# Attention loop of a two-layer cross-attention kernel: the fixed round replaced by one written order for each engine

### Which function is being tuned?

```python
# layer 0: x (32, 56, 256), ctx (32, 1500, 128)
mem    = ctx @ W_mem.T
c      = softmax(x @ mem.T / sqrt(256)) @ mem
fused  = x + sigmoid(concat(x, c) @ W_gate.T + b_gate) * c
x      = rmsnorm(fused) * norm_w
# layer 1
q      = layernorm(x, ln_q) @ Wq * 64 ** -0.5
k, v   = split(ctx @ Wkv)
attn   = softmax(where(mask, q @ k.T, finfo.min))   # 16 heads of 64
x      = x + tanh(attn_gate) * ((attn @ v) @ Wo)
x      = x + tanh(ff_gate) * (gelu(layernorm(x, ln_ff) @ W1) @ W2)
```

### What was edited?

The loop of each of the three engines is replaced by a list of calls. In TensorE's list the tile scored last is two to six tiles ahead of the tile transposed next, where the loop had three (toward the end no scores are left). `contexts0`, `queries1`, `absorb`, `values` and `attention_out_split` take the range of products that they issue, and some of them are issued in two or three parts between tiles (`contexts0(1, 1)`, both `queries1`, `absorb(1, 0)`, `values(0, 1)`, `attention_out_split(0, 0)`, `hidden(0, 0)`). `queries1(1, 1)` now comes behind `absorb(1, 0)`, where it waits for the first `queries_lo`, and `absorb` waits for its own half of the queries alone. `values(1, 0)` comes behind the last `attend`, and the last stage is part of the list. No computation is added or left out.

```diff
@@ -171,7 +171,7 @@
-        AB = (((0, 1), (2, 7)), ((7, 6), (7, 6)))
+        AB = (((0, 1), (2, 7)), ((7, 6), (6, 7)))
...
         W1B, YB = ((6, 7), (5, 4)), (6, 0)
             def fast():
...
+                values_hi(1)
+                exp_tile(0)
+                exp_tile(1)
+                exp_tile(2)
+                exp_tile(3)
+                probs_hi(0)
+                probs_hi(1)
+                exp_tile(4)
+                probs_hi(2)
+                gate(1)
+                squares(1)
+                outputs_in(0)
+                probs_hi(3)
+                exp_tile(5)
+                rows_in(1)
+                probs_hi(4)
+                exp_tile(6)
+                out_weights_hi(0)
+                exp_tile(7)
+                exp_tile(8)
+                queries_in(1, (0,))
+                exp_tile(9)
+                probs_hi(5)
+                probs_hi(6)
+                probs_hi(7)
+                outputs_in(1)
+                exp_tile(10)
+                exp_tile(11)
+                queries_hi(1, 0)
+                probs_hi(8)
+                out_weights_hi(1)
+                exp_tile(12)
+                probs_hi(9)
+                queries_in(1, (1,))
+                probs_hi(10)
+                probs_hi(11)
+                outputs_in(2)
+                exp_tile(13)
...
+                exp_tile(27)
+                outputs_in(8)
+                probs_hi(24)
+                probs_hi(25)
+                outputs_in(9)
+                probs_hi(26)
+                probs_hi(27)
+                rows2_in(0)
+                outputs_in(10)
+                outputs_in(11)
                 values_in(1, 0, True)
-                outputs_in(len(GROUPS) - 1)
 
...
             def fast():
...
+                masked(0)
+                masked(1)
+                reciprocal(0)
+                masked(2)
+                normalise(0)
+                reciprocal(1)
+                masked(3)
+                normalise(1)
+                reciprocal(2)
+                masked(4)
+                normalise(2)
+                reciprocal(3)
+                contexts0_in(1)
+                normalise(3)
+                probs_lo(0)
+                contexts0_T_in(1)
+                probs_lo(1)
+                masked(5)
+                probs_lo(2)
+                fuse(1)
+                masked(6)
+                hat(1)
+                masked(7)
+                reciprocal(4)
+                normalise(4)
+                rows_in(1)
+                reciprocal(5)
+                normalise(5)
+                masked(8)
+                probs_lo(3)
+                reciprocal(6)
+                masked(9)
+                probs_lo(4)
+                normalise(6)
+                reciprocal(7)
+                masked(10)
+                normalise(7)
+                reciprocal(8)
+                masked(11)
+                probs_lo(5)
+                normalise(8)
+                probs_lo(6)
+                probs_lo(7)
+                masked(12)
+                reciprocal(9)
+                normalise(9)
+                queries_lo(1, 0, (0,))
+                reciprocal(10)
+                probs_lo(8)
+                normalise(10)
+                reciprocal(11)
+                normalise(11)
+                queries_lo(1, 0, (1,))
+                masked(13)
+                probs_lo(9)
+                reciprocal(12)
+                normalise(12)
+                masked(14)
+                probs_lo(10)
+                probs_lo(11)
+                reciprocal(13)
+                masked(15)
+                normalise(13)
+                reciprocal(14)
+                queries_lo(1, 1, (0,))
+                queries_lo(1, 1, (1,))
+                masked(16)
+                probs_lo(12)
+                normalise(14)
+                reciprocal(15)
+                probs_lo(13)
+                normalise(15)
+                masked(17)
...
+                masked(27)
+                normalise(26)
+                probs_lo(23)
+                residual(0)
+                probs_lo(24)
+                reciprocal(27)
+                hat2(0)
+                normalise(27)
+                probs_lo(25)
+                rows2_in(0)
+                probs_lo(26)
+                probs_lo(27)
...
-            def queries1(h, k):
+            def queries1(h, k, tiles=range(4)):
                 pe.wait_ge(wq_in[k], 16)
                 pe.wait_ge(v_lnT, h + 1)
-                for i in range(4):
+                if h and k:
+                    pe.wait_ge(v_q, 4 * h + 1)
+                for i in tiles:
                     for t in range(DT):
                         if i == 0 and t == 1:
                             pe.wait_ge(a_lnT, h + 1)
                         ins = mm(ps[:, QB[h][k], i * T:(i + 1) * T], wq[:, k, t, i * 128:(i + 1) * 128],
                                  lnT[:, t, :], start=(t == 0), stop=(t == DT - 1))
-                ins.then_inc(pe_q, 1)
-
-            def absorb(h, k):
+                if tiles[-1] == 3:
+                    ins.then_inc(pe_q, 1)
+
+            def absorb(h, k, pairs=range(4)):
 
                 pe.wait_ge(wk_in, 16)
-                pe.wait_ge(a_qT, 2 * h + (k + 1 if h == 0 else 2))
+                pe.wait_ge(a_qT, 2 * h + k + 1)
                 if h and k:
                     pe.wait_ge(v_q, 4 * h + 2)
-                for i in range(4):
+                for i in pairs:
                     for r in range(2):
...
             def fast():
-                for n in range(-LEAD, TILES):
-                    if n + LEAD < TILES:
-                        score_tile(n + LEAD)
-                    if n == 1:
-                        contexts0_T(1)
-                    if 0 <= n + 1 < TILES:
-                        probs_T(n + 1)
-                    if n - 1 in ENDS:
-                        attend(ENDS[n - 1])
-                    if n == -3:
-                        contexts0(1, 0)
-                        contexts0(1, 1)
-                    elif n == -1:
-                        contexts0(1, 2)
-                    elif n == 1:
-                        projections0(1)
-                    elif n == 4:
-                        rows1(1)
-                    elif n == 5:
-                        queries1(1, 0)
-                    elif n == 6:
-                        queries1(1, 1)
-                    elif n == 7:
-                        absorb(1, 0)
-                    elif n == 11:
-                        absorb(1, 1)
-                    elif n == 15:
-                        values(0, 0)
-                    elif n == 18:
-                        values(0, 1)
-                    elif n == 20:
-                        attention_out_split(0, 0)
-                    elif n == 22:
-                        attention_out_split(0, 1)
-                    elif n == 25:
-                        rows2(0)
-                    elif n == 26:
-                        hidden(0, 0)
+                score_tile(0)
+                score_tile(1)
+                contexts0(1, 0)
+                contexts0(1, 1, range(0, 2))
+                score_tile(2)
+                score_tile(3)
+                contexts0(1, 1, range(2, 4))
+                score_tile(4)
+                contexts0(1, 2)
+                probs_T(0)
+                probs_T(1)
+                contexts0_T(1)
+                probs_T(2)
+                score_tile(5)
+                projections0(1)
+                score_tile(6)
+                probs_T(3)
+                attend(0)
+                score_tile(7)
+                score_tile(8)
+                rows1(1)
+                score_tile(9)
+                probs_T(4)
+                queries1(1, 0, range(0, 3))
+                score_tile(10)
+                probs_T(5)
+                queries1(1, 0, range(3, 4))
+                score_tile(11)
+                attend(1)
+                probs_T(6)
+                probs_T(7)
+                score_tile(12)
+                absorb(1, 0, range(0, 2))
+                probs_T(8)
+                absorb(1, 0, range(2, 4))
+                attend(2)
+                probs_T(9)
+                score_tile(13)
+                queries1(1, 1, range(0, 3))
+                probs_T(10)
+                queries1(1, 1, range(3, 4))
+                probs_T(11)
+                score_tile(14)
+                score_tile(15)
+                absorb(1, 1)
+                attend(3)
+                probs_T(12)
+                score_tile(16)
+                probs_T(13)
+                attend(4)
+                score_tile(17)
+                score_tile(18)
+                attend(5)
+                probs_T(14)
+                score_tile(19)
+                probs_T(15)
+                probs_T(16)
+                score_tile(20)
+                score_tile(21)
+                values(0, 0)
+                values(0, 1, range(0, 2))
+                score_tile(22)
```

(188 more changed lines are left out.)

### Where does the old version spend its time?

The page is one execution under the profiler, slowest core; times in us unless marked ns, Lnnn a source line. Parts: engine busy times, 40 slices in busy tenths (PEclk is TensorE's granted clock), DMA queues, the critical chain, the costliest instruction groups (busy, mean ns, idle before and its releaser), DMA issues.

```text
span 120.7 us, 2407 instructions; the slowest of 8 cores (118.3 to 120.7 us)
## 1 busy us (share of the span) xinstructions
PE 111.6 (92%) x858; PEld 97.4 (81%) x858; DVE 74.4 (62%) x221; ACT 63.0 (52%) x159; POOL 25.4 (21%) x36
## 2 busy tenths in 40 slices
PE   6999899999999959999966999999999899999992
PEld 6964667539988839799956999999999599897991
DVE  0445466458097999997489199977979932234011
ACT  5002774125964846785693379958764723441110
POOL 3200053259950601504004001420002000001000
PEclk9999999999999999999998699999999999999999
DMA  3899999999985000000350000000000000000101
GB/s 62 258 236 299 343 322 312 332 217 296 311 284 228 5 0 0 0 5 0 111 236 0 5 0 3 0 5 0 0 0 0 0 5 0 3 0 3 54 8 43
DMA packets 3634, 12.03 MB, mean 100 GB/s; under 512 B 413, under 2 KB 930, under 8 KB 3234
## 3 DMA queue, kind: packets, MB, share of 16 engines
q1 hardware_dynamic: 3608, 11.83, 32.1%
q10 hardware_dynamic: 10, 0.00, 0.0%
HBM read 11.57 MB, written 0.26 MB: 98 GB/s over the span
## 4 chain that ended last, share of the span: by engine, by line
PE 80%; DVE 13%; issue 3%; ACT 1%; DVEq 0%; ACTq 0%
PE ps L1199 6%; PE ps L1095 6%; PE ps L1133 5%; PE ps L1122 5%; PE ps L1017 5%; PE ps L1048 4%; PE ps L1146 4%; PE ps L1148 4%; PE ps L1147 4%; PE ps L1108 4%; PE ps L969 3%; PE ps L1123 3%; PE ps L1162 3%; PE ps L1124 3%; PE ps L1219 3%
## 5 line engine op out<-in xcount | busy, mean ns | idle before, releaser
L484 ACT ACTIVATE ctxT<-ctxT,cmin 128x375 f32<-128x375 f32 x28 | 17.1, 610 | 6.5 <-DVE cmin L779 6.4
L796 DVE TENSOR_TENSOR pT_lo<-ps,pT_hi 125x384 fp32r<-125x384 f32 x28 | 15.4, 552 | 6.5 <-ACT pT_hi L491 6.3
L779 DVE CUSTOM_DVE_ANT_0 ctxT<-ps,mbias 128x375 f32<-128x375 f32 x28 | 15.1, 542 | 2.4 <-PE ps L1124 2.0
L491 ACT ACTIVATE pT_hi<-ps 125x384 fp32r<-125x384 f32 x28 | 13.6, 486 | 1.8 <-PE ps L1133 1.8
L1133 PE MATMUL ps<-ident,ctxT 128*125 128x128 f32 x84 | 13.8, 275 | 0.4 <-DVE ctxT L790 0.3
L790 DVE TENSOR_SCALAR ctxT<-ctxT,rsum 128x375 f32<-128x375 f32 x28 | 13.2, 472 | 1.0
L1133 PEld LDWEIGHTS ps<-ident,ctxT 128*125 128x125 f32 x84 | 12.7, 187 | 1.0 <-DVE ctxT L790 0.9
L1122 PE MATMUL ps<-cT_hi,q_hi 128*128 128x376 f32 x28 | 11.3, 404 | 2.2 <-DVE q_lo L771 2.1
L1146 PE MATMUL ps<-pT_hi,cn_hi 125*128 125x256 f32 (+1 forms) x36 | 12.3, 341 | 0.0
L1147 PE MATMUL ps<-pT_lo,cn_hi 125*128 125x256 f32 (+1 forms) x36 | 11.4, 316 | 0.0
L1148 PE MATMUL ps<-pT_hi,cn_lo 125*128 125x256 f32 (+1 forms) x36 | 11.4, 315 | 0.0
(11 more groups left out here) (137 smaller groups left out, 229.3 us busy)
## 6 DMA issues: line engine op xcount, KB each, us to landing
ctx<-in_ctx SPq DMA_DIRECT2D x5, 512.0 KB, 19.0
ctxT<-in_ctxt SPq DMA_DIRECT2D x3, 500.0 KB, 12.0
w_shared<-in_wq SPq DMA_DIRECT2D x2, 512.0 KB, 14.7
wo<-in_wo SPq DMA_DIRECT2D x1, 1024.0 KB, 21.7
ctxT<-in_w SPq DMA_DIRECT2D x1, 1024.0 KB, 8.3
w_shared<-in_w SPq DMA_DIRECT2D x1, 1024.0 KB, 5.4
ctx<-in_ctx SPq DMA_DIRECT2D x2, 256.0 KB, 5.2
wkT<-in_wkt SPq DMA_DIRECT2D x1, 512.0 KB, 15.5
```

What stands on the lines that cost most here:

```text
L484: nc.scalar.activation(v, v, ACT.Exp, bias=cmin[:, n:n + 1], scale=-1.0, accum_out=sums[:, n:n + 1]).then_inc(a_exp, 1)
L491: nc.scalar.activation(pT_hi[0:KP, u % 2, :, cols], transposed(n), ACT.Copy).then_inc(a_pT, 1)
L779: v.tensor_tensor_reduce(out=sc[:, n % RING, :], in0=ps[:, SB[n % 2], ODD:ODD + CH], in1=mbias[:, b, :], scale=-1.0, scalar=-NEG, op0=ALU. ...
L796: v.tensor_tensor(pT_lo[0:KP, u % 2, :, cols], transposed(n), pT_hi[0:KP, u % 2, :, cols].bitcast(fp32), ALU.subtract).then_inc(v_pT, 1)
```

### What were the times without the change?

| what | before |
|---|---|
| median of 3 runs | 122.89 us (122.88 to 134.98) |
| profiled execution, its own time | 122.56 us |
| its span, slowest core (all cores) | 120.7 us (118.3 to 120.7) |
| TensorE (PE) busy | 111.6 us, 92% |
| VectorE (DVE) busy | 74.4 us, 62% |
| ScalarE (ACT) busy | 63.0 us, 52% |
| GpSimd (POOL) busy | 25.4 us, 21% |
| chain that ended last, by engine | PE 80%, DVE 13%, issue 3%, ACT 1% |

### Did it help?

The edit saved 5.0% of the run time.

The kernel after the change takes 116.77 us (median of 4 runs, 116.37 to 117.89). Against the kernel before, run on the same chip, the ratio is 0.9497 with a 95% interval of 0.9373 to 0.9620: 5% faster. The profiled execution took 117.89 us. These are its page's first lines, the clock and the chain by engine, for its slowest core, core 7.

What follows compares the result with a forecast made beforehand. TensorE was taken to bound most of the loop, VectorE short stretches. Savings of 2.1 + 1.6 + 0.7 + 0.2 less 0.6 us gave 4.0 us, hence 118.9 us forecast, range 116.6 to 121.6 us.

Steps and rivals of the forecast that it cites:

- the early gap: TensorE's first idle stretch, 1.47 us at 40 to 45 us; half of it, 0.7 us, was to be won.
- What bounds the loop: Attention loop: TensorE bounds it for most of its length, VectorE in short stretches where TensorE pauses.
- VectorE's lumps: Loop: the fixed round hands VectorE work in lumps; the change lets it take late tiles' steps out of them.
- The stall of 2.1 us: TensorE's wait of the second half's scores for VectorE's `q_lo`; all 2.1 us were to go.
- The clock, 1.6 us: Right behind the 2.1 us wait, TensorE's granted clock averages 0.66 over 5 us; 1.6 us were to be won.
- 2.1 + 0.7 + 0.2: TensorE's idle time to be won: the `q_lo` wait, half of the first gap, and 0.2 of the last 0.49 us.
- The seams, 0.6 us: Score matmuls behind large products take 0.37 instead of 0.17 us; three more such places were to cost 0.6 us.
- What can be won lies on the chain: Loop: the gain was counted from TensorE's idle stretches of 1.47, 2.11 and 0.49 us and the lowered clock.
- The last stage stays: Last stage: a gapless run of matmuls, claimed to stay as long as it is.
- The risk that was priced: Misplaced VectorE or ScalarE operations stop TensorE twice, 2 us each plus 1.7 us clock dips: about 127 us; slower by over 2%: 0.07.

Runs made afterwards that it cites:

- the filler: The kernel before with nine matmuls of a constant tile added ahead of the scores of tile 14, in the place of TensorE's wait: 121.80 us, ratio 0.9912.

### Why was the prediction right, and what it mis-sized?

**The main cause.** The kernel became faster because TensorE no longer runs out of work in the attention loop. From the start of the first score matmul to the start of the last output matmul (the loop length), a core needs 76.1 us where it needed 82.8 to 83.2 us on five cores and 81.5 us on the other three. On core 2, 6.8 us shorter, about 1.4 us of that is TensorE's clock, which fell behind a stall; 2.4 us come from where the calls stand in the order at an unchanged lead, and 3.0 us from the scores running further ahead. With the lead held to that of the old round in the new lists (the capped lead) the kernel took 119.15 us instead of 116.77 us, at a loop length of 79.1 us. What of the 2.4 us is owed to TensorE's list and what to VectorE's was not separated. The splitting of large products, the part of the change that is easiest to see, gave nothing: with six of them put back whole the length was 75.7 us, half a microsecond less. The prediction forecast 118.9 us, with 116.6 us as the lower bound of its range; the measured 116.77 us lie just inside it, because the early gap and the time hidden in busy stretches (both below) gave more than the sum had for them.

**What bounds the loop: right. That VectorE's lumps are what to cure: not borne out.** The prediction said that TensorE bounds the loop and idles where VectorE is full, because the fixed round gives VectorE its work in lumps. The chain of waits of the kernel before shows the first part on core 2: five VectorE operations, nearly gapless, ahead of the first scores of the second half (start us, us, what).

```profile
59.91 0.55 DVE ctxT L779
...
60.47 0.54 DVE q_lo L771
...
61.44 0.55 DVE pT_lo L796
61.99 0.46 DVE ctxT L779
...
62.45 0.55 DVE q_lo L771
...
63.05 0.44 PE ps L1122
```

When only the second query product was moved behind the first absorbed one, in the old round, VectorE's idle time ahead of this run fell from 3.0 to 1.3 us, but the run itself kept its length of 3.1 us. What changed was TensorE: the moved product stood in the place of the wait, of which 0.2 us were left. The loop length fell by 1.3 us against a core at full clock, the clock no longer fell, and the kernel took 120.51 us against 122.91 us. VectorE's longest wait of the kernel before, 2.6 us on core 2, comes behind the stall, at 65.5 to 68.1 us, where the clock is down; on the three cores at full clock its longest wait for a transposed tile is 1.3 or 1.4 us.

**The stall of 2.1 us: right in size, for another reason.** All of it went, and the only wait of TensorE that the view lists for the loop is 0.2 us. The prediction gave as the reason that `queries_lo` and the scores of the second half are spread out. They are, but that made nothing shorter: from VectorE's first `q_lo` of this half to the end of its second it took 2.6 us before and takes 3.6 us after. TensorE has work in the meantime. Core 2 after the change, the second query product and the first scores of the second half:

```profile
58.52 1.49 PE L1243 MATMUL ps<-lnT,w_shared 128*128 128x112 f32 x12
...
60.19 0.60 PE L1243 MATMUL ps<-lnT,w_shared 128*128 128x112 f32 x4
...
60.88 0.42 PE L1271 MATMUL ps<-cT_hi,q_hi 128*128 128x376 f32 x1
```

**The clock, 1.6 us: right in kind, a little high.** With matmuls of a constant tile in the place of the wait, and nothing else changed, the clock stayed at 1.00 and the kernel took 121.80 instead of 122.91 us, 1.1 us less; in the loop length the fall costs 1.3 to 1.6 us. It was counted once for the time of the slowest core, which is right: five of eight cores had it in the profiled execution.

**The early gap: mis-sized.** The prediction took half of the 1.47 us at 40 to 45 us, "since VectorE is full there and its work stays". The gap shrank to 0.10 us, and what did it was mostly the lead. With the new lists but the lead of the old round TensorE still idled 1.45 us at 40 to 50 us, where it had idled 1.73 us before and idles 0.27 us now (core 2). Before (start:end, length, busy us and instructions of TensorE, of its weight loads, VectorE, ScalarE and GpSimd, granted clock, DMA share, GB/s):

```profile
40.00:45.00 5.00, 3.54 (x21) 2.94 (x20) 4.93 (x15) 2.72 (x9) 0.79 (x1) 1.00 0.00 0
45.00:50.00 5.00, 4.73 (x31) 4.27 (x30) 4.76 (x17) 3.17 (x11) 1.97 (x6) 1.00 0.00 0
```

That VectorE is full there was no bound: it still has 4.63 of the 5 us at 40 to 45 us, while TensorE, free to score further ahead, has work. Over the whole stretch from 35 to 110 us, TensorE's idle time on core 2 fell from 4.45 to 0.42 us, 4.0 us, where the prediction had 2.1 + 0.7 + 0.2 = 3.0 us.

**The seams, 0.6 us: right in sum, by luck.** The prediction charged three added seams at 0.2 us each, for the slow first matmul behind a piece of a large product. The six products that were put back whole had seven added pieces, and together these cost 0.5 us, about 0.07 us a piece.

**"What can be won lies on the chain", in the idle time and the clock: the step that failed.** Idle time and clock give 4.0 + 1.4 = 5.4 us on core 2, the seams take 0.5 us, and the length fell by 82.9 - 76.1 = 6.8 us. So 1.9 us came from stretches in which TensorE was shown as busy. The sum's terms for idle time and clock could not hold this, and that is most of why 4.0 us were forecast where 0.0503 x 122.9 = 6.2 us came; the early gap adds to it. The same is seen between two kernels at full clock: from the capped to the free lead TensorE's idle time at 40 to 110 us falls by 69.73 - 67.85 = 1.9 us, and the length by 3.0 us. Part of it is waiting that a busy row hides, since a matmul is shown as busy up to a modelled end and the next one can start sooner. Ahead of the stall of the kernel before, the transposes of a tile start at 60.44 us and are shown busy to 60.94 us; one tile earlier, without a wait, the next score started 0.25 us after the start of the transposes. So that wait is by estimate about 2.4 us long, not 2.1. Counted from the start of each matmul to the start of the next, without the gaps that are shown, the 84 transposes of probabilities took 9.5 us of the loop before (core 5, at full clock) and take 8.6 us after, and the matmuls of `attend` 16.3 and 15.7 us; from the capped to the free lead, 1.0 us of the remaining 1.1 us is in the scores. How much of this is such waiting, and how much a cost of switching between kinds of matmul, was not isolated.

The busy time of the weight loads, the second column of a stretch, moves with the length: 62.65 us at 40 to 110 us with the lead capped and 65.75 us with it free, 3.1 us more in the same 70 us. For the kernel before, on core 5, which had the full clock:

```profile
sum 70.00, PE 65.47 PEld 60.59 DVE 51.57 ACT 42.56 POOL 9.77; mean PE 4.68 PEld 4.33 DVE 3.68 ACT 3.04 POOL 0.70
```

Against 65.75 us after, this is 5.2 us less, and the lengths of these two differ by 81.6 - 76.1 = 5.5 us. Both kernels have the same loads, so this counts the work that came forward into the fixed stretch; it was no forecast. The Trainium skill, Perfetto Trace Analysis, section Identifying the Most-Contended Engine, says that matmul busy time is a poor measure of how far TensorE is from its best and that the busy share of the weight loads is a better one. Within the fixed stretch the measurements agree in both pairs; over the whole span the share was 81% before and is 82% after, though the kernel is 5% faster.

**The last stage stays: right as far as the trace shows.** From the last matmul of the last `attend` to the end of the last matmul the kernel before took 17.3 us on core 2; after, 18.8 us, of which 0.9 + 0.9 us are `values(1, 0)` and half of `hidden(0, 0)`, which stood ahead of that point before.

**The risk that was priced, new stalls at the heads of the queues, did not come.** The longest wait of TensorE in the loop is 0.2 us, although each engine's order is now fixed call by call.

### What carries over to other kernels?

When a round of fixed shape serves several engines, look for the place where the bounding engine waits for another, and for a large piece of its own work that doesn't depend on that wait. Standing in the wait, such a piece costs little; ahead of it, it is paid in full on top of the wait. Then let the stage that fills the buffers run further ahead. Here these were worth 1.3 and 3.0 us. Don't split products for the sake of splitting. Don't take the idle time that a profile shows on TensorE as all that can be won: between cores at full clock 4.1 us of it went, and the loop became 5.5 us shorter.

### What did the runs show of the hardware that was not expected?

The stall of 2.1 us is the same on every core of the kernel before, but the clock fell on five cores only. Core 5, microsecond by microsecond, has the same gap as core 2 and keeps 1.00 behind it (start:end, length, busy us of TensorE, its weight loads, VectorE, ScalarE and GpSimd, granted clock, DMA share, GB/s):

```profile
61.00:62.00 1.00, 0.21 (x2) 0.02 (x1) 0.96 (x4) 1.00 (x4) 0.00 (x0) 1.00 0.00 0
62.00:63.00 1.00, 0.00 (x0) 0.00 (x0) 1.00 (x4) 1.00 (x3) 0.13 (x1) 1.00 0.00 0
63.00:64.00 1.00, 0.68 (x4) 0.68 (x5) 0.96 (x3) 0.47 (x2) 1.00 (x1) 1.00 0.00 0
64.00:65.00 1.00, 1.00 (x9) 1.00 (x8) 1.00 (x3) 0.00 (x0) 0.15 (x1) 1.00 0.00 0
```

With the idle stretch filled, no core of eight had the fall. The other executions agree: the mean granted clock of a core was under 0.99 for 56 of the 104 cores in 13 executions of the kernel before, and for 2 of 80 in ten with the filler. In all 13 the slowest core was one of those. A fall in the loading stage gives such a mean, too (0.985 on core 7 after the change), but it is rarer: 2 of 32 cores in the four executions after the change. This stall therefore costs TensorE its time and, on some cores, 1.3 to 1.6 us more; since the slowest core counts, the kernel pays it nearly always.

After the change the loop length repeats within 0.1 us over the cores of the profiled execution, yet the loops start 33.8 to 37.3 us into the span. The latest, on core 7, follows a wait of 2.3 us for a transfer and a fall of the clock to 0.50 in the loading stage. In that execution the start, not the loop, is what spreads the cores' spans from 112.7 to 116.1 us.
